# A decoder layer on one core: order of the first layer norms, of the first scores and of ScalarE's copies among the experts

## The diff under test

Three edits, all of order, with no operation added or taken away:

- VectorE makes the variance of the first batch directly behind its sum and moves the others with it; the relative table is made behind the second scaling. ScalarE copies the first transposed batch ahead of the squares of the third.
- TensorE no longer waits for VectorE's bias add of the last values (psO_read) ahead of the first scores.
- Between the experts ScalarE reads PSUM out in eight places for work of other batches (copies and exponentials of the gates); each comes two turns later, across the border between two batches where it lay there.

```diff
@@ -635,8 +635,8 @@
             squares(0)
             squares(1)
+            copy_first(0)
             squares(2)
-            copy_first(0)
             squares(3)
             project_k(0)
             copy_first(1)
@@ -836,21 +836,21 @@
                 if k + 1 < ALL_TURNS:
                     rectify(k + 1)
                 square(k)
-                if b == 0 and i == 1:
+                if b == 0 and i == 3:
                     copy_weights(1, psO[0:TB * E, 0:T])
-                if b == 0 and i == 3:
+                if b == 0 and i == 5:
                     copy_back(B - 1)
-                if b == 0 and i == 4:
+                if b == 0 and i == 6:
                     copy_front(2, psO[:])
-                if b == 0 and i == 6:
+                if b == 0 and i == 8:
                     exp_gate(2, psO[:, 0:TB * E])
-                if b == 1 and i == 4:
+                if b == 1 and i == 6:
                     copy_weights(2, psM[0:TB * E, T:2 * T])
-                if b == 1 and i == 8:
+                if b == 2 and i == 1:
                     copy_front(3, psO[:])
-                if b == 2 and i == 0:
+                if b == 2 and i == 2:
                     exp_gate(3, psM[:, 0:TB * E])
-                if b == 2 and i == 6:
+                if b == 2 and i == 8:
                     copy_weights(3, psM[0:TB * E, T:2 * T])
@@ -1036,16 +1036,16 @@
             c.loop(0, 0, FIRST_LN * B)
             first_sum(0)
+            first_variance(0)
             first_sum(1)
+            first_scale(0)
+            first_sum(2)
+            first_variance(1)
+            first_sum(3)
+            first_scale(1)
             dve.wait_ge(a_loaded, 16)
             v.tensor_scalar(rel0[:], ca["rel"][0:HD, :], ca["rel"][0:HD, 0:1], None,
                             ALU.subtract).then_inc(rel0_ready, 1)
-            first_sum(2)
-            first_variance(0)
-            first_sum(3)
-            first_scale(0)
-            first_variance(1)
-            first_scale(1)
             project_q(0)
             first_variance(2)
             first_scale(2)
@@ -1493,7 +1493,6 @@
             pe.wait_ge(ctx_k_copied, 1)
             pe.wait_ge(ctx_v_copied, 1)
             pe.wait_ge(qT_ready, PRO)
-            pe.wait_ge(psO_read, PRO)
             pe.wait_ge(scores_read, PRO)
             def scores(s):
```

## The program it belongs to

```python
def _layernorm(x, axis=-1, eps=1e-05):
    m = jnp.mean(x, axis=axis, keepdims=True)
    v = jnp.var(x, axis=axis, keepdims=True)
    return (x - m) / jnp.sqrt(v + eps)

def attn(x, Wq, bq, Wk, bk, Wv, bv, Wo, bo, rel_key):      # causal, 16 heads of 8
    q, k, v = heads(x @ Wq + bq), heads(x @ Wk + bk), heads(x @ Wv + bv)
    scores = q @ k.T
    bias = (q @ rel_key.T)[clip(j - i + 255, 0, 255)]
    attn = softmax(where(j <= i, (scores + bias) * scale, -inf))
    return join(attn @ v) @ Wo + bo

def ffn(x, gate_w, lb_bias, w1, w2, cfc, cproj):
    logits = x @ gate_w.T
    idx = top_k(logits + lb_bias, 2)
    w = sigmoid(logits[idx]); w = w / (sum(w) + 1e-6)
    moe = sum over chosen e of w[e] * (square(relu(x @ w1[e].T)) @ w2[e].T)
    return moe + square(relu(x @ cfc.T)) @ cproj.T

x = x + attn(_layernorm(x), ...)
x = x + xattn(_layernorm(x), ctx, ...)
x = x + ffn(_layernorm(x), ...)
```

## Where the time went without the edit

| | |
|---|---|
| time, median of 3 runs | 482.44 us (482.2 to 482.85) |
| the profiled execution | 484.4 us, its span 482.6 us |
| busy: PE, PEld, DVE, ACT, POOL | 440.4, 278.1, 328.5, 266.4, 162.1 us |
| mean granted TensorE clock | 0.979 |
| chain that ended last | PE 70%, DVE 16%, issue 5%, ACT 5%, DMA 3% |

### Profiler output for the unedited kernel

One profiled execution on the slowest core, in us unless ns is written; L12 is line 12 of the kernel. 1 busy time (PEld: TensorE's weight loads), 2 busy tenths in 40 slices (PEclk: granted clock), 3 DMA queues, 4 the chain that ended last, 5 costly groups with the idle time before them and its releaser, 6 DMA issues.

```text
span 482.6 us, 17239 instructions
## 1 busy us (share of the span) xinstructions
PE 440.4 (91%) x7304; PEld 278.1 (58%) x7304; DVE 328.5 (68%) x672; ACT 266.4 (55%) x815; POOL 162.1 (34%) x95
## 2 busy tenths in 40 slices
PE   0989999999997999999799999998978989999996
PEld 0555755756654756655665665573445435666765
DVE  3647886558878378877757986867576687465633
ACT  5447466566566366565435645645444466554663
POOL 5278492224424834240951350193200000001000
PEclk9999999999999799999799999999898999999999
DMA  8220000000000000000000000000000005504050
GB/s 285 81 98 19 27 3 24 26 24 16 14 23 3 24 25 7 21 24 3 24 3 24 4 3 3 1 5 1 1 2 0 1 1 175 177 22 168 31 196 24
DMA packets 17465, 19.49 MB, mean 40 GB/s; under 512 B 1659, under 2 KB 14575, under 8 KB 17263
## 3 DMA queue, kind: packets, MB, share of 16 engines
q1 hardware_dynamic: 17391, 18.41, 11.8%
HBM read 16.17 MB, written 2.16 MB: 38 GB/s over the span
## 4 chain that ended last, share of the span: by engine, by line
PE 70%; DVE 16%; issue 5%; ACT 5%; DMA 3%; SPq 0%; POOL 0%; DVEq 0%; ACTq 0%; POOLq 0%
PE psT L1546 15%; PE psS L1517 13%; PE psS L1527 8%; PE psOM L1483 8%; PE psT L1916 5%; PE psS L1899 4%; DVE neg_max L1127 2%; DVE x_max L1110 2%; PE psS L1746 2%; ACT prob L710 2%; PE psOM L1627 2%; PE psT L1627 2%; DMA q_both<-w_scratch 2%; DVE pt_even L1091 2%; PE psOM L1773 1%
## 5 line engine op out<-in xcount | busy, mean ns | idle before, releaser
L710 ACT ACTIVATE prob<-psS,neg_max 128x208 f32<-128x208 f32 (+23 forms) x256 | 121.1, 480 | 73.0 <-DVE neg_max L1127 40.2
L475 POOL TENSOR_TENSOR stat<-stat,pack_a_sb 128x4 f32<-128x4 f32 (+2 forms) x16 | 54.7, 3417 | 158.7 <-DVE stat L930 117.5
L1127 DVE TENSOR_REDUCE neg_max<-psS 128x2 f32<-128x672 f32 (+9 forms) x96 | 77.0, 802 | 43.1 <-PE psS L1527 42.4
L1546 PE MATMUL psT<-pack_a_sb,prob 128*128 128x128 f32 (+4 forms) x640 | 95.4, 285 | 6.6 <-DVE pt_even L1091 3.5
L1546 PEld LDWEIGHTS psT<-pack_a_sb,prob 128*128 128x128 f32 (+4 forms) x640 | 65.5, 133 | 45.8 <-issue 27.0
L1517 PE MATMUL psS<-k_v,q_both 64*32 64x336 f32 (+23 forms) x2048 | 88.8, 402 | 3.0 <-ACT prob L710 1.7
L1527 PE MATMUL psS<-rel_shifted,q_both 36*32 36x268 f32 (+16 forms) x2048 | 72.4, 339 | 0.0
L509 POOL TENSOR_TENSOR q_both<-qT,pack_a_sb 128x1024 f32<-128x1024 f32 x16 | 31.7, 1983 | 84.6 <-PE psS L1527 80.2
L1527 PEld LDWEIGHTS psS<-rel_shifted,q_both 36*32 36x32 f32 x2048 | 38.0, 109 | 24.4 <-issue 17.5
L710 ACT ACTIVATION_READ_ACCUMULATOR prob<-psS,neg_max 128x1 f32 x256 | 50.8, 199 | 0.0
L1916 PEld LDWEIGHTS psT<-pack_b_sb,prob 128*128 128x128 f32 x288 | 36.1, 191 | 18.3 <-DVE prob L1373 11.1
(11 more groups left out here) (180 smaller groups left out, 605.9 us busy)
## 6 DMA issues: line engine op xcount, KB each, us to landing
q_rep<-q_scratch SPq DMA_DIRECT2D x128, 32.0 KB
k_v<-w_scratch SPq DMA_DIRECT2D x8, 512.0 KB, 6.6
q_both<-w_scratch SPq DMA_DIRECT2D x8, 512.0 KB, 6.7
pack_b_sb<-pack_b_dram SPq DMA_DIRECT2D x1, 1641.5 KB, 9.5
X<-x_dram SPq DMA_DIRECT2D x4, 256.0 KB, 5.1
q_scratch<-qT SPq DMA_DIRECT2D x4, 256.0 KB, 2.1
out_dram<-X SPq DMA_DIRECT2D x4, 256.0 KB, 2.3
pack_a_sb<-pack_a_dram SPq DMA_DIRECT2D x1, 535.0 KB, 4.4
```

The source lines that it names most:

```text
L475: nc.gpsimd.tensor_tensor(st[:, 5, 0:groups], st[:, 2, 0:groups], ca["root"][0:parts, 0:groups], ALU.pow).then_inc(seeded, 1)
L710: ins = nc.scalar.activation(prob[:, s % 4, half, 0:wide], psS[:, bank + half, at:at + wide], ACT.Exp, bias=neg_max[:, s % 4, half:half + ...
L1127: v.tensor_reduce(neg_max[:, s % 4], psS[:, bank:bank + 2, 0:read_width(*divmod(s, BS))], AX_X, ALU.max, negate=True).then_inc(max_ready, 1)
L1546: ins = nc.tensor.transpose(psT[0:w, k % 2, at:at + T], prob[:, s % 4, half, j * T:j * T + w], ident)
```

## Forecast, written ahead of the run

TensorE was taken to bound both stages touched, its idle stretches there being what can be won. 482.44 - 1.8 (prologue) - 3.0 (experts) = 477.6 us, range 476.0 to 480.3; faster by over 0.2% 0.90.

## Timing with the edit

The kernel now needs 1.2% less time.

| | before | changed |
|---|---|---|
| time, median (range), 4 runs each | 482.41 us (482.2 to 482.85) | 477.81 us (476.53 to 478.96) |
| the profiled execution, its span | 484.4, 482.6 us | 476.53, 474.7 us |
| mean granted TensorE clock of it | 0.979 | 0.986 |

The ratio of the runs is 0.9875, 95% interval 0.9843 to 0.9907: faster by 0.9 to 1.6%. The medians lie 4.6 us apart, the spans of the two profiled executions 7.9 us. To see why these differ, each trace is cut at two events that both show: the first scores, and the first product of the expert turns. This gives three stretches: the prologue, the middle with all of attention, and the expert stage. The views by stretches follow, of before and then of the changed kernel; the columns are the stretch, its length, busy us (and instructions) of PE, PEld, DVE, ACT and POOL, then the granted clock, the DMA share and GB/s.

A forecast was written before the change was run, and what follows sets the result against it.

The forecast's parts named there:

- the experts' term: Expert stage: ScalarE no longer idles at copies whose source isn't made yet, so TensorE's next product isn't late; about 3.0 us.
- Prologue, forecast 1.8 us: Prologue: variance directly behind its sum, wait for last values gone; first scores near 28.6 instead of 30.47 us.
- The two gains of the prologue: Prologue: first transposes about 1.8 us earlier, and the 1.20 us wait for the last values' bias add gone.
- the moved table: Prologue, the price: table transfers run about 13.7 to 19.2 us, q_rep loads begin near 21.3 instead of 17.97.
- seven bubbles at 0.45 us: Expert stage: estimated TensorE bubbles that go when ScalarE's copies come two turns later, refill included; about 3.0 us.
- consumers of the copies keep a turn or more of slack: Expert stage: users of the later copies still get them in time, though the copy before the last gate is tight.
- The last gate's copy: Expert stage: the copy before the last gate has only some 0.3 us of slack.
- The strongest way to the other side: q_rep loads take 7.2 us, first scores 0.6 us later, expert bubbles stay open, late gates: 483.4 us; slower given 0.04.

## Afterwards

### Why the prediction was right

The main cause of the gain is shown in two stages. The first scores come 2.2 us earlier (30.47 to 28.26 us), chiefly by the new order of the first norms (1.7 us with the order alone), and the expert stage is 3.0 us shorter (74.39 to 71.40 us), because ScalarE no longer sits idle ahead of work that TensorE waits for. Each was kept when made alone: with the prologue's edits alone the kernel took 1.6 us less (0.4 to 2.9), with the experts' alone 2.3 us less (1.1 to 3.5). The sum of the prediction was 4.8 us and 477.6 us; measured were 4.6 us between the medians and 477.81 us. That the two lie 0.2 us apart is in part luck: the four executions of the changed kernel spread over 2.4 us, and two errors in the experts' term cancel. The stages themselves show 5.2 us.

- **Prologue, forecast 1.8 us.** The steps were right. The first transposes were to come 1.8 us earlier and came 1.81 earlier (11.46 to 9.65 us). The forecast put the first q_rel at 25.5 to 28.1 us, held back by the eight table transfers and the query store behind them, and TensorE's first scores behind it at 28.6; the trace has 25.58 to 28.12 and 28.26. Two other kernels with the same prologue have the first scores at 28.60 and 28.61. The 4.2 us from the start of the q_rep loads to q_rel were put in without a row, and measured 4.6 to 4.9 us in these three; the loads began 0.3 us sooner than forecast.
- **What the forecast left out there.** In the old order the variance stood behind a second sum that itself waited for the input (2.26 us in the kernel before). In three executions with the old order the first transposes start at 10.89, 11.46 and 11.67 us, in four with the new at 9.64 to 9.71. So the order is worth 1.2 to 2.0 us at that point, by when the input lands, and 1.8 is what the one trace gives.
- **The two gains of the prologue overlap.** The forecast had their sum eaten into by the moved table. The wait for the last values taken away alone brought TensorE's scores 1.0 us closer to the products ahead of them (2.25 to 1.25 us). The new order with that wait kept had its first scores at 28.76 us, 0.50 us behind the bias add and 0.36 us behind q_rel, where they follow q_rel by 0.14 us without the wait. So on top of the new order the wait's removal added some 0.2 us (an estimate), since q_rel ends nearly at the same time. With the table made early, q_rel no longer bound.
- **Experts, forecast 3.0 us from seven bubbles at 0.45 us** (3.15 us by its own factors). ScalarE's idle time ahead of the copies was the right mechanism. The total is right by two errors that cancel. The waits of TensorE fell from nine with 3.2 us to three with 1.8 us. The seven that went had 2.44 us of waiting, and the product behind each wait advances the chain by 1.16 us instead of 0.89, 0.27 more. That makes 2.44 + 7 x 0.27 = 4.3 us, or 0.62 us a bubble, not 0.45.
- **The step that failed: "consumers of the copies keep a turn or more of slack".** The last batch's weights do not. Their copy came 0.9 us later behind its transpose (1.22 against 0.31 us), their store took 0.75 us longer to its load's issue (2.16 against 1.41 us), and the first load lands 3.87 us after its issue. The first weighing of that batch had its operand only at 459.2 us, and TensorE idled 1.00 us. With the refill this costs 1.00 + 0.27 = 1.27 us, and 4.3 - 1.3 = 3.0. With this one copy put back by two turns the expert stage was 70.79 us instead of 71.40: 1.27 us won, 0.38 + 0.27 of the old bubble returned. The last gate's copy, which the forecast had as the tight one, caused no wait.
- **The strongest way to the other side** had q_rel start 7.2 us behind the start of the q_rep loads, as in the kernel before; it started 4.6 us behind (21.02 to 25.58 us). In the kernel before q_rel followed directly on GpSimd's work ahead of it (23.19 to 25.17 us), so the 7.2 us were no measure of the loads.
- **What the two spans show too much.** They lie 7.9 us apart, of which 2.7 are in the untouched middle. There the length went with the clock and not with the edits: 374.6 to 375.0 us in four kernels whose execution had a mean granted clock of 0.979, 373.7 and 374.3 in two at 0.982, 372.3 and 372.4 in two at 0.986, among them one with the old prologue. At a mean clock of 0.986 the two executions of the changed kernel took 477.1 us on the mean and four of the kernel before, taken later, 482.2, 5.0 us apart, near the 5.2 of the stages. A gain read from the two spans alone would have been over half again too large.

Open in part is why the store of the weights takes longer in the later place. It did so for the last two batches in all three kernels that had both late, and for the third batch where only that one was late (2.1 to 2.8 us from its issue to that of the loads, 1.4 otherwise). In each of these seven stores the profile shows a transfer of 16 KB of the program's own instructions that starts between 0.1 us ahead of the store's issue and 0.8 us behind it, and the last packets of the store move apart from the others. In none of the other 25 stores of the eight traces does one fall between 0.5 us ahead of the issue and the landing; in the kernel before, those nearest to the last two stores come over 4 us later. So the likely cause is that the later place meets the transfer of instructions. No run moved that transfer alone, so this is argued and not shown. The Trainium skill's page "DMA: Bandwidth & Descriptors" (section "Anatomy of one DMA — SWDGE (gpsimd) path") gives, for the path that GpSimd issues, a fixed cost of about 2.0 us for a transfer however small. The 16 KB stores here are issued by the sync engine, another path: the short ones landed in 1.38 us, below that figure, the last batch's in the changed kernel in 2.14 us.

### What to carry to other kernels

Where an engine runs ahead, place a side job where its source is ready, but follow its result to the last consumer too: one that feeds a store, a load and then the critical engine (here 2.14 + 3.87 us) wants the early place even at the price of a bubble. Count a bubble of a pipelined TensorE with the longer product behind it (0.27 us here), and two waits that end together as little more than one (1.0 us alone, some 0.2 us on top of the new order). Cut both traces at the same events before a difference of spans is given to an edit.

### What the runs showed of the hardware

In all eight traces the first products run at half the rate, while the profile's granted clock of the prologue reads 1.00. Two projections of 512 columns took 2.05 us at the start and 1.02 later, the ratio of the clock's levels of 1.2 and 2.4 GHz, after TensorE had been idle since the start of the kernel. From the timeline of the kernel with the table early:

```profile
13.52 1.91 PE L1442 MATMUL psS<-xnT,pack_a_sb 128*128 128x512 f32 x2
15.23 1.06 PE L1432 MATMUL psT<-pack_a_sb,stage 128*128 128x128 f32 x4
16.08 1.59 PE L1448 MATMUL psOM<-pack_a_sb,xnT 128*128 128x128 f32 x8
...
18.38 1.02 PE L1442 MATMUL psS<-prob,pack_a_sb 128*128 128x512 f32 x2
```

In the changed kernel the same eight value products took 1.06 us. In three kernels with one and the same code up to there they took 1.06 us (the kernel before), 1.43 (the experts' edits alone) and 1.83 (the wait alone taken away). The way from the first transposes to the last value products was then 16.8, 17.2 and 17.6 us. Where the fast rate sets in thus differs from execution to execution, by up to 0.8 us of prologue. The Trainium skill, page "TensorE: Matmul & The Clock Gate", section "Part 1: The HAM clock gate", says that the throttled state is the default, that activity releases it, and that the number of slow products varies between runs of one kernel; the durations agree, while the granted clock of the profile does not show the slow stretch. In the dense middle, where TensorE is busy 94% of the time, the granted clock fell in places. In four kernels cut in steps of 10 us the falls lie near 150, near 230 and between 330 and 370 us, with means of a step from 0.66 up; a fifth has no fall near 150 and one to 0.52 near 230. What brings them is open. The shortest and the longest middle differ by 2.7 us.
